# Token norm, update sums and decay coefficients: three phases made one, working on raw rows

## What was changed

One phase takes the place of the first three. It loads the rows in quarters on SyncE's queue, and Dx, Dy, E and the small constants on ScalarE's. Dx is centred along its rows like Dy, and the loop over 16 groups works on the raw rows: ScalarE copies the turned rows, VectorE takes the row statistics of the next group with bn_stats. The scales of the rows are worked out behind the loop, turned once, and multiplied into the sums and the coefficients. The attention reads its rows from the tile on chip (`W["h2"]`, the same tile as `W["e"]`) and not from DRAM. The scale of the doubly normed row goes into a decay table for each step, which GpSimd makes (`weighted`) and VectorE uses in place of the constant table.

```diff
--- before.py
+++ after.py
-def token_norm_phase(nc, sems, W, h_img, txt, d, le_dram):
...
-def update_phase(nc, sems, W, X, d, usum):
+def update_phase(nc, sems, W, X, d, h_img, txt, usum, coef):
...
+            pe.wait_ge(s.eye_in, 16)
+            pe.wait_ge(s.dx_ready, 1)
+            for q in range(2):
+                ins = nc.tensor.transpose(pu[:, 0, q, CT:CH], rawx[:, q].rearrange("p h d -> p (h d)"), W["eye"][:, :])
+            ins.then_inc(s.dx_turned, 1)
+            pe.wait_ge(s.dy_ready, 1)
+            for q in range(2):
+                nc.tensor.transpose(pr[:, q, 0:P], rawy[:, q].rearrange("p h d -> p (h d)"), W["eye"][:, :])
+            for q in range(2):
+                ins = nc.tensor.transpose(pr[:, q, P:P + D], rawe[:, q, :], W["eye"][0:D, 0:D])
+            ins.then_inc(s.dy_turned, 1)
             turned(0)
+            pe.wait_ge(s.dxt_ready, 1)
...
+            pe.wait_ge(s.scale_ready, 1)
+            pe.wait_ge(s.sp_ready, n // 2)
+            nc.tensor.transpose(pr[:, 0, 0:T], w[:, 5, :], W["eye"][0:T, 0:T]).then_inc(s.scale_turned, 1)
         @block.scalar
         def _(act):
+            for side in range(2):
+                act.dma_start(rawx[:, :, side], d["Dx"].rearrange("(q p) d -> p q d", p=P)).then_inc(s.dx_in, 16)
+            act.dma_start(W["eye"][:, :], d["eye"]).then_inc(s.eye_in, 16)
+            for side in range(2):
+                act.dma_start(rawy[:, :, side], d["Dy"].rearrange("(q p) d -> p q d", p=P)).then_inc(s.dy_in, 16)
+            act.dma_start(rawe[:, :, :], d["E"].rearrange("d (q n) -> d q n", q=2)).then_inc(s.dy_in, 16)
+            act.dma_start(W["decay"][:, :], d["decay"]).then_inc(s.const_in, 16)
+            for half in range(2):
+                act.dma_start(W["Wr"][D * half:D * half + D, :], d["Wr"]).then_inc(s.const_in, 16)
             def turned_out(i):
+                act.wait_ge(s.tr_done, i + 1)
+                at_least(act, s.fy_done, i - 1)
+                nc.scalar.copy(et[:, i % 2, :], pt[:, i % 2, 0:CT]).then_inc(s.vt_ready, 1)
             turned_out(0)
             for i in range(n):
                 if i + 1 < n:
                     turned_out(i + 1)
+                act.wait_ge(s.fy_done, i + 1)
+                for q in range(2):
+                    nc.scalar.activation(tokens_of(i, 0, q), image_pairs(pu[:, 0, q, 0:CT]), ACT.Relu).then_inc(s.u_in0, 1)
+            act.wait_ge(s.aggr, 1)
+            nc.scalar.activation(w[:, 4], w[:, 3], ACT.Sqrt).then_inc(s.act_step, 1)
+            act.wait_ge(s.aggr, 2)
+            nc.scalar.activation(w[:, 4], w[:, 2], ACT.Sqrt).then_inc(s.act_step, 1)
+        @block.vector
+        def _(dve):
+            ve = nc.vector
+            c = Chain(dve, s.step)
+            def centred(raw, k):
+                rows = raw[:, :, :, :].rearrange("p q h d -> p (q h) d")
+                c.then(ve.tensor_reduce(mid[:, k, :], rows, AX.X, ALU.add))
+                c.then(ve.tensor_scalar(mid[:, k, :], mid[:, k, :], 1.0 / D, None, ALU.mult))
+                return ve.tensor_tensor(rows, rows, spread_over(mid[:, k, :], D), ALU.subtract)
+            def stats(i):
+                if i % 4 == 0:
+                    dve.wait_ge(rows_in[i // 4], 32)
+                for b in range(8 * i, 8 * i + 8):
+                    ve.bn_stats(st[:, b, :], h[:, b, :]).then_inc(s.bn_done, 1)
+            def sums_out(j):
+                dve.wait_ge(s.fx_done, 2 * j + 2)
+                ve.tensor_copy(row[:, j, :], pr[:, j % 2, 0:CT]).then_inc(s.sp_ready, 1)
+            c.then(ve.memset(ones[:, :], 1.0))
+            c.then(ve.memset(eps[:, :], EPS))
+            dve.wait_ge(s.dx_in, 32)
+            centred(rawx, 0).then_inc(s.dx_ready, 1)
+            dve.wait_ge(s.dy_in, 48)
+            centred(rawy, 1).then_inc(s.dy_ready, 1)
+            dve.wait_ge(s.dx_turned, 1)
+            ve.tensor_copy(dxt[:, :].rearrange("p (q n) -> p q n", q=2), pu[:, 0, :, CT:CH]).then_inc(s.dxt_ready, 1)
+            dve.wait_ge(s.dy_turned, 1)
+            c.then(ve.tensor_copy(W["DyT"][:, :].rearrange("p (q n) -> p q n", q=2), pr[:, :, 0:P]))
+            c.then(ve.tensor_copy(W["ET"][:, :, :], pr[:, :, P:P + D]))
+            stats(0)
+            for i in range(n):
                 dve.wait_ge(s.fy_done, i + 1)
                 for q in range(2):
                     ve.tensor_scalar(tokens_of(i, 1, q), image_pairs(pu[:, 1, q, 0:CT]), 0.0, None, ALU.max).then_inc(s.u_in1, 1)
                 if i >= 2 and i % 2 == 0:
                     sums_out(i // 2 - 1)
+                if i + 1 < n:
+                    stats(i + 1)
+            dve.wait_ge(s.bn_done, B)
+            norm_statistics(nc, c, st, w, eps[:, :])
+            dve.sem_inc(s.aggr, 1)
+            c.then(ve.tensor_scalar(w[:, 0], w[:, 3], EPS, None, ALU.subtract))
             sums_out(n // 2 - 1)
+            dve.wait_ge(s.act_step, 1)
+            ve.reciprocal(w[:, 5], w[:, 4]).then_inc(s.scale_ready, 1)
+            dve.wait_ge(s.scale_ready, 1)
+            c.then(ve.tensor_tensor(w[:, 1], w[:, 5], w[:, 5], ALU.mult))
+            c.then(ve.tensor_tensor(w[:, 1], w[:, 1], w[:, 0], ALU.mult))
+            c.then(ve.tensor_scalar(w[:, 2], w[:, 1], EPS, None, ALU.add))
+            dve.sem_inc(s.aggr, 1)
+            dve.wait_ge(s.scale_turned, 1)
+            c.then(ve.tensor_copy(rt[:, :], pr[:, 0, 0:T]))
+            dve.wait_ge(s.act_step, 2)
+            c.then(ve.reciprocal(w[:, 6], w[:, 4]))
+            c.then(ve.tensor_tensor(W["rho"][:, :], w[:, 5], w[:, 6], ALU.mult))
+            dve.wait_ge(s.sums_in, 16)
+            c.then(ve.tensor_tensor(us[:, :], us[:, :], rt[:, :], ALU.mult))
             c.then(ve.tensor_tensor_scan(sg[:, :], us[:, :], us[:, :], 0.0, ALU.max, ALU.max))
             c.then(ve.tensor_scalar(sg[:, :], sg[:, :], 0.0, None, ALU.is_gt))
             c.then(ve.tensor_copy(sm[:, 0:1], us[:, 0:1]))
@@ -1621,10 +1585,30 @@
             c.then(ve.scalar_tensor_tensor(out=sm[:, 1:T], in0=sg[:, 0:T - 1], scalar=DECAY, in1=us[:, 1:T],
                                            op0=ALU.mult, op1=ALU.add))
             c.then(ve.tensor_scalar(sm[:, :], sm[:, :], 1e-12, None, ALU.max))
+            c.then(ve.reciprocal(sg[:, :], sm[:, :]))
+            c.then(ve.tensor_scalar(cf[:, 1, :], sg[:, :], DECAY, None, ALU.mult))
             c.then(ve.memset(cf[:, 1, 0:1], 0.0))
+            ve.tensor_tensor(cf[:, 0, :], sg[:, :], rt[:, :], ALU.mult).then_inc(s.coef_ready, 1)
+        @block.sync
+        def _(eng):
+            for g, part in enumerate(quarters):
+                eng.dma_start(h[0:S, part], h_img.rearrange("n g (t d) -> t (n g) d", d=D)[:, part]).then_inc(rows_in[g], 16)
+                eng.dma_start(h[S:T, part], txt.rearrange("b t d -> t b d")[:, part]).then_inc(rows_in[g], 16)
+            loaded = expert_weights(nc, eng, X, d, s.w_in)
+            eng.wait_ge(s.sp_ready, n // 2)
+            rows = usum.rearrange("(j c r h) t -> c h j r t", c=2, r=4, h=2)
+            for k in range(2):
+                for side in range(2):
+                    at = 32 * (2 * k + side)
+                    eng.dma_start(rows[k, side:side + 1], row[at:at + 1].rearrange("p j (r t) -> p j r t", r=4)).then_inc(s.y_out0, 16)
+            eng.wait_ge(s.y_out0, 64)
+            eng.dma_start(us[:, :], usum).then_inc(s.sums_in, 16)
+            eng.wait_ge(s.coef_ready, 1)
+            eng.dma_start(coef.rearrange("q b t -> b q t"), cf[:, :, :]).then_inc(s.y_out1, 16)
+            eng.wait_ge(s.w_in, loaded)
+            eng.wait_ge(s.const_in, 48)
+            eng.wait_ge(s.y_out1, 16)
-def decay_phase(nc, sems, usum, coef):
...
-            hv = h_img.rearrange("(n a) g (t d) -> n t (a g) d", a=NB // G, d=D)
-            tv = txt.rearrange("(n b) t d -> n t b d", b=NB)
+            def rows_of(k):
+                return W["h2"][:, bass.ds(NB * k, NB), :]
...
-                    eng.dma_start(le[:, par], le_dram[:, bass.ds(NB * k, NB), :]).then_inc(le_in[par], 16)
+                    eng.dma_start(le[:, par], rows_of(k)).then_inc(le_in[par], 16)
...
-                    eng.dma_start(hb[0:S, 1 - par], hv[j]).then_inc(h_in[1 - par], 16)
-                    eng.dma_start(hb[S:T, 1 - par], tv[j]).then_inc(h_in[1 - par], 16)
+                    eng.dma_start(hb[:, 1 - par], rows_of(j)).then_inc(h_in[1 - par], 16)
...
+            def weighted(j, par):
+                decay = W["decay"][:, :].rearrange("s (o t) -> s o t", o=1).broadcast_to([T, NB, T])
+                at_least(pool, s.s_ready, 2 * (j - 1))
+                gp.tensor_tensor(dk[:, par], decay, spread_over(W["rho"][:, bass.ds(NB * j, NB)], T), ALU.mult).then_inc(s.dk_ready, 1)
             def body(k, par, r):
                 if valid(k + 2):
                     scale(k + 2, par, r + 1)
+                    weighted(k + 2, par)
                 j = k - 1
                 if valid(j):
-                    pool.wait_ge(h_in[1 - par], 32 * (r + par))
```

(155 more changed lines are left out.)

13 lines of the change are left out of this document (2 added, 11 removed).

## The program it belongs to

```python
    h = jnp.concatenate([h, txt], axis=1)
    h = h + _L0_attn_ref(_layernorm(h, axis=-1), L0_attn_E, L0_attn_Dx, L0_attn_Dy)
    h = h + _L0_ffn_ref(_layernorm(h, axis=-1), ...)
...
        def step(carry, v_prev):
            x_state, rho = carry
            x_update = jax.nn.relu(v_prev @ Dx.T)
            x_t = X_DECAY * x_state + x_update
            x_t = x_t / jnp.maximum(jnp.sum(jnp.abs(x_t), axis=-1, keepdims=True), L1_EPS)
            a_star = jnp.einsum('bdn,bn->bd', rho, x_t)
            y_core = _ln(a_star) @ Dy.T
            y_t = jax.nn.relu(y_core) * jax.nn.relu(x_t)
            v_star = _ln(y_t @ E.T)
            rho_t = U_DECAY * rho + _ln(v_prev)[:, :, None] * x_t[:, None, :]
            return ((x_t, rho_t), v_star)
```

## Baseline

| What | us |
|---|---|
| Median of 3 runs | 2844.6 (2840.78 to 2845.64) |
| Profiled execution, its own time | 2844.13 |
| Span of its profile | 2842.0 |
| First small load of the tokens issued | 1879.92 |
| First turned rows copied in the update phase | 1972.55 |
| Products of two groups of the update phase rectified | 2034.15 and 2038.29 |
| Load of the sums issued in the coefficient phase | 2046.97 |
| First coefficient load of the attention issued | 2056.85 |
| Two of the attention's norm chains begin | 2185.66 and 2198.43 |

### Profiler output for the unedited kernel

How to read it: one execution, slowest core, us unless ns; L and a number is a source line. 1 busy time by engine, 2 the same in 40 slices (tenths; PEclk the granted TensorE clock), 3 DMA queues, 4 the chain that set the end, 5 groups by cost and what they waited for, 6 DMA issues and landing times. The chain is left out here.

```text
span 2842.0 us, 191312 instructions
## 1 busy us (share of the span) xinstructions
PE 2335.1 (82%) x88270; PEld 1448.0 (51%) x88270; DVE 1962.0 (69%) x3140; ACT 1050.2 (37%) x1781; POOL 504.2 (18%) x619
## 2 busy tenths in 40 slices
PE   5799999878999997699999875732568934899998
PEld 3466666545666664466666531211257731444444
DVE  5588888765888886488888660016379954577776
ACT  3433333242333333233333240001115641677776
POOL 1034421101343110034421100000033400000000
PEclk9899999998999998799999887965879957999999
DMA  3257666517999992499999647972023312788886
GB/s 83 63 145 177 171 154 165 139 51 246 324 324 312 315 315 77 128 307 325 320 313 309 210 154 291 428 178 70 11 82 106 95 24 56 118 139 145 141 144 105
DMA packets 254128, 515.81 MB, mean 181 GB/s; under 512 B 77871, under 2 KB 127343, under 8 KB 233135
## 3 DMA queue, kind: packets, MB, share of 16 engines
q1 hardware_dynamic: 246152, 505.30, 62.7%
q10 hardware_dynamic: 7799, 8.12, 1.3%
HBM read 298.54 MB, written 214.78 MB: 181 GB/s over the span
## 5 line engine op out<-in xcount | busy, mean ns | idle before, releaser
L906 ACT ACTIVATE p_v<-p_ps,k_scale_bias 128x1024 f32<-128x1024 f32 x384 | 441.5, 1200 | 888.2 <-PE p_ps L777 888.2
L887 POOL COPY k_xm<-p_sp 64x288 f32<-64x288 f32 x372 | 260.0, 699 | 1187.2 <-DVE p_sp L310 1171.0
L300 DVE STREAM_TRANSPOSE p_vt<-p_v 128x1024 f32<-128x1024 f32 x384 | 451.3, 1214 | 7.2 <-ACT p_v L906 7.2
L777 PEld LDWEIGHTS p_ps<-k_idfty,p_t 32*64 32x64 f32 x24576 | 292.3, 135 | 178.7 <-issue 178.6
L2169 DVE TENSOR_TENSOR x_ht<-x_ht,x_mask 128x384 f32<-128x384 f32 x512 | 261.8, 555 | 148.8 <-ACT x_ht L2140 106.4
L2140 ACT ACTIVATE x_ht<-x_ph,w_b 128x384 f32<-128x384 f32 x576 | 302.8, 577 | 142.1 <-PE x_ph L2192 142.1
L305 DVE STREAM_TRANSPOSE p_at<-p_ps 128x1024 f32<-128x1024 f32 x192 | 228.5, 1228 | 151.2 <-PE p_ps L278 151.2
L777 PE MATMUL p_ps<-k_idfty,p_t 32*64 32x64 f32 x24576 | 320.1, 237 | 11.3 <-issue 11.3
L786 PEld LDWEIGHTS p_ps<-p_vt 128*32 128x32 f32 x24576 | 219.8, 109 | 100.6 <-issue 100.6
L2208 PE MATMUL x_pe<-x_ht,w_w 64*64 64x384 f32 x2304 | 249.2, 488 | 12.5 <-DVE x_ht L2169 8.8
L2192 PE MATMUL x_ph<-x_et,w_w 64*64 64x384 f32 x2304 | 250.3, 492 | 10.9 <-DMA x_et<-expert_inputs 6.3
(11 more groups left out here) (319 smaller groups left out, 2663.4 us busy)
## 6 DMA issues: line engine op xcount, KB each, us to landing
field<-p_v SPq DMA_DIRECT2D x768, 256.0 KB, 5.8
p_v<-field SPq DMA_DIRECT2D x128, 1024.0 KB
x_mask<-expert_weights SPq DMA_DIRECT2D x32, 1536.0 KB, 14.7
l_v<-field SPq DMA_DIRECT2D x16, 2048.0 KB, 26.6
k_xm<-field SPq DMA_DIRECT2D x12, 2048.0 KB, 28.6
at_cf<-state_coefficients SPq DMA_DIRECT2D x32, 384.0 KB
k_mixw<-field SPq DMA_DIRECT2D x4, 2048.0 KB, 27.1
k_mixw<-in_L_tok_fw_dram SPq DMA_DIRECT2D x48, 144.0 KB, 4.0
```

Source lines behind the costliest of these rows:

```text
L300: return nc.vector.transpose(cols(vt), cols(px.rearrange("p (g m) -> p g m", g=G)))
L777: ins = nc.tensor.matmul(ps[64 * a1:64 * a1 + 64, g, col:col + S], lines, K["idfty"][rows, :], start=False, stop=True, skip_group_check=True)
L887: nc.gpsimd.tensor_copy(view[64 * k:64 * k + 64, :, j, :, G * i:G * i + G], sp[64 * j:64 * j + 64, :, :, 16 * k:16 * k + M1].rearrange("p ...
L906: nc.scalar.activation(field[:, 2 * q:2 * q + 2, CH * half:CH * half + CH], ps[:, e, 2 * q:2 * q + 2, :], ACT.Relu, bias=bias, scale=scale ...
```

## Forecast, written ahead of the run

Before the update loop, phases in series with no overlap count fully in the end time; the update loop keeps its ring, and the attention pays on its own. 2844.6 - 77 (head) + 15 (attention) = 2782 us, range 2765 to 2798.

## Measured

Change in run time: -1.5%.

The changed kernel took 2794.3 us (median of 4, 2789.3 to 2798.6), the kernel before 2842.7 us beside it: ratio 0.9847, interval 0.9816 to 0.9877. On the 2844.6 us of the forecast that is 43.5 us saved (35 to 52) and a time of 2801 us, where 62.6 us and 2782 us (at most 2798) were forecast.

What follows compares the result with a forecast made beforehand.

Steps and rivals of the forecast that it cites:

- The head: Ahead of the update loop: 93 us before, the loop starting 15 us (10 to 27) after the first issue, returning about 77 us.
- The loop: Update loop: VectorE and TensorE keep their ring, statistics fit into VectorE's 2.66 us wait, 4.14 us a group as before.
- the tail: Behind the update loop: one barrier less gives 1 us, which the added small operations about use up.
- The step that failed: Attention: GpSimd's added product, about 1.8 us, delays VectorE's statistics chain 1.0 to 1.2 us a step, 15 us in all.
- the ring through the outputs: Attention loop: the ring on which the added 1.0 to 1.2 us a step was expected to fall, in 14 steps.

## Review

### Why the forecast had the direction right and the size wrong

**What decided the outcome.** The one phase on raw rows took 80.6 us out ahead of the update loop: from the first load to the first turned rows it was 92.6 us before and 12.0 us after. The attention gave 43.4 us of it back, 262.4 to 305.8 us, through one added GpSimd product per step (the decay table, 96x768, 1.47 us alone), with which the attention stays in an order of its operations that costs 17.1 us a step and not 12.6. With the table product left out alone (VectorE takes the constant table) the kernel took 2752.7 us and its attention 260.7; with the product alone put into the kernel before, its result unused, the attention went to 302.8 us.

**The head.** The forecast said 77 us, with 15 us left; it was 80.6 with 12.0 left. Of it 15.0 us hang on the queue of their own: with the small loads behind the rows again the head took 27.0 us and the kernel 2815.3 us and not 2794.3. The other 66 us are left for the dropped passes over the rows, the stores, the barriers and the loads in quarters; no run takes these apart. Head, loop and attention by their profiles make 80.6 - 3.0 - 43.4 = 34 us saved, just below the measured interval (35 to 52); what is missing to the 43.5 us lies in stages that were not changed, which differ by some us between two executions.

**The loop and the tail.** A group stayed at 4.14 us, as forecast. Two early groups ran at the low clock, 3 us; the tail did not change.

**The step that failed.** "So I expect 1.0 to 1.2 us a step, on the ring through the outputs, in 14 steps: 15 us given back." That is, the product was to hold VectorE's norm chain, the small operations on the row statistics, and nothing else was to move. The wait exists: a VectorE operation with two inputs in SBUF waits while GpSimd holds its turn. With GpSimd's addition of the rows made to wait for the scans, the norm chain's first operation took 1.11 us in place of 0.18, and most steps 13.4 us in place of 12.6. But in the changed kernel that hold never occurs (0.18 to 0.19 us in every step). What is held there is the second of VectorE's two scans, and that cost 43 us and not 15.

The step is a race between the addition and the second scan. In the steps of 12.6 us of the kernel before, the addition came 2.5 us after the start of the scans, found the second under way (the first takes 1.7 us) and waited. In the changed kernel it came at 1.59 to 1.63 us in all 13 steps with scans, just ahead of the second scan. The scan then stood behind the addition and the two scales: 8.02 us for the pair and not 3.41. The step took 17.1 us and not 12.6; the first twelve take 204.2 us together where they took 160.7, which is the 43 us. The order is what costs: with the addition made to wait for the scan, the scans took 3.41 us, the attention 278.3 us and the kernel 2779.7 us.

How the product brings the order about is shown in part. It does not make the first held step: the kernel before starts with the addition at 1.63 us and held scans too, in its first and third step, and in neither of the two was the norm chain held (0.18 us); from the fourth on it is out of that order. Without the product the loop leaves it; with the product it stays in it, or falls back into it. A held norm chain is not needed for that: with the table made behind the chain, so that nothing held it, the kernel still ran at 17.1 us a step from the first on (2801.2 us). The time of the addition hangs on ScalarE's norm of the rows, which begins 1.3 us before the scans in the held steps and 0.3 to 0.4 us before them in the steps of 12.6 us. There TensorE's products for ScalarE start later, behind ScalarE's copies of the logits in every second step; with only these copies moved ahead, the first free addition came at 1.59 us and not at 2.62.

**The rest of the cost.** TensorE waits 3.84 us for the held scan, and its granted clock was 0.90 over each such step from the third on (its 32 score products took 4.45 us and not 2.96). When the order was repaired, the clock took its share in another way: with the table made behind the norm chain and the addition made to wait for the scan, steps of up to 20.6 us at 0.71 to 0.80 came between steps of 13, 2780.7 us. Only when ScalarE's two copies of the logits were put ahead of its norm of the rows did the clock stay at 1.00, from the third step on, and the kernel took 2751.4 us, a ratio of 0.970. The same wait and the same early copies in the kernel before brought nothing measurable (2833.2 us, 0.9963 to 1.0007), so the 2751.4 us is what this change gives with its attention in order.

**Signs that were in the profile.** The kernel before showed both orders: its first additions of the attention stand 18.0, 12.0, 16.8 and 13.3 us apart, with scans of 8.03 us in two of them, before it settles at 12.6. A loop that shows two step times can be thrown into the longer one.

**What stays open.** Why the kernel before leaves the held order and the kernel with the product does not: the additions of the first and the third step came at 1.63 us and held the scan, that of the fourth at 1.66 us did not. Why the held scan did not get its turn between GpSimd's three operations, while in the kernel before a small VectorE operation (1.83 us where it takes 0.18) ran between two scales. Also why the clock fell in some of the repaired steps: in one, TensorE had waited 2.60 us before, but with the copies early and the table as changed, steps at 0.76 to 0.82 remained.

### What to carry to other kernels

Pricing an added operation by the first thing it holds isn't enough where two engines take turns: look which operation comes second at each meeting, and by how much (here the addition once beat the scan by 0.05 us), make that order explicit with a wait, and look at the other engines' waits and the clock again, since the wait for the scan alone was not enough here (2779.7 us, and 2751.4 with the table and the copies of the logits moved as well). If early steps of a loop take other times than the later ones, price both modes. Small loads that the first product needs belong on another queue than the bulk, which was worth 15 us here, from the first load to the first turned rows.

### What the hardware showed beyond that

A VectorE scan held by GpSimd stayed held for an addition and two scales in a row (6.36 us for one scan of 1.7), not for one operation. A wait on GpSimd in the kernel before, where nothing else changed, made the attention of the profiled execution 22 us longer (284.7 against 262.4) and the kernel 2856.8 us against 2838.2; in the steps that grew, TensorE's granted clock was 0.70 to 0.77. With the copies of the logits early as well, these steps were gone (2833.2 us). A GpSimd product with both inputs broadcast (96x768) took 1.47 us alone, less than one with plain inputs on 128 partitions (1.79 us).
